# A hybrid attention and expert layer on one core: output products, down products, exponentials and two ups in another order

## Chip, cores and metric

The kernel runs on one core of a Trainium2 chip, in one launch. The metric is the device time of an execution in microseconds, from the first to the last instruction and what lies around it. Engines are TensorE (PE, its weight loads PEld), VectorE (DVE), ScalarE (ACT), GpSimd (POOL) and SyncE (SP), each with its own queue of instructions in program order; semaphores tie them together.

## The reference

Four layers are applied to x of shape (2, 512, 256), each as `x = x + layer(layernorm(x))`:

```python
x = x + attn_a(_layernorm(x), ...)   # 16 heads of 128, 4 key/value heads, causal, rotary, normalized q and k, gated, out @ w_o.T
x = x + ffn(_layernorm(x), ...)      # 64 experts, top 4, 32 slots each, and 2 shared experts of 256 hidden columns
x = x + attn_b(_layernorm(x), ...)   # 16 heads of 16, 4 key/value heads, causal, rotary, out @ Wo
x = x + ffn(_layernorm(x), ...)      # the same weights as the first ffn
```

The expert layer itself:

```python
xg = flat[tok_table]
y = einsum(silu(xg @ gate_w) * (xg @ up_w), down_w)
out = zeros.at[tok_table].add(y * w_table)
out = out + einsum(silu(flat @ sh_gate_w) * (flat @ sh_up_w), sh_down_w)
```

## The kernel before

The 1024 tokens lie as 8 tiles of 128 (`NT`), 4 for each batch entry (`ST`). Every engine has its own hand-written program in its block, and the order of the work is what stands there; nothing is planned by a scheduler. Semaphores count finished steps.

**Large attention.** `step(s, r)` on each engine runs a pipeline of 38 steps (`LAST`). In step r, TensorE does the scores of head r - 5 (L1457), the values of head r - 6 (L1471), and transposes the probabilities of head r - 5 (L1545); ScalarE copies the transposed probabilities into `pT` (L736). In the last steps the output product of a tile of 128 tokens is put between them, in two pieces: `project_early(n)` (L1420) sums twelve heads, `project_late(n)` (L1428) the last four, into one of three PSUM banks (`OUT_BANK`). VectorE then adds it to x (`add_output`, L952) and starts the layernorm of the next layer. `project_late` stands behind the values and ahead of `project_early` in steps 34 to 37.

**Expert layers.** `experts(l)` runs twice. The tokens are routed on VectorE and TensorE, and `tokens_ready` starts GpSimd: 16 gathers of 128 rows (L649), then 16 scatters of the experts' results to memory (L658), one for each group of four experts. TensorE runs a loop over 16 groups (`it`): transposes (L1826), gate and up (L1835), transposes of the hidden rows (L1843), down (L1852), each with a copy or activation on ScalarE and a product on VectorE between. Around it lie the two shared experts as 8 blocks of 512 columns (`HIDDEN`): gates (L1599) ahead of the loop with their Silu on ScalarE (`silu_shared`, L837), ups (L1792) with a product on VectorE (`product`, L1293), two ahead of the loop and six behind it. ScalarE also takes the exponentials of the router's logits (L852), which wait for VectorE's `shift`.

Behind the loop, for each of 8 tiles: TensorE's shared down product (L1864, into bank 4 + n % 4, so that it waits for the addition of tile n - 4 from the fifth on) and on top of it the fourth returned row (L1868). The returned rows come back from memory, issued by SP when all scatters have landed (L512). ScalarE scales the first row (L876), GpSimd adds it (L666), VectorE adds rows two and three (`add_rows`, L1347) and then the PSUM bank (`add_product`, L1354). The order on VectorE is add_rows(n + 1), add_product(n).

**Between the first expert layer and the small attention.** `ln_moments`, `ln_power` (GpSimd, L539) and `ln_apply` (L907) are the layernorm; `turn_xn(2, 0)` (L1389) transposes the first four tiles, `first_projected` (L1623) gives the first group of heads. ScalarE copies it (L744), GpSimd multiplies by the cosines (`by_cos`, L571), VectorE by the sines and adds (`first_rotated`, L1164 and L1168). Then come the splits on ScalarE (`part`, L776), `first_rest`, `first_thirds` and the transposes L1645.

## Time and profile before

| | |
|---|---|
| median of 3 runs | 744.15 us (743.03 to 746.19) |
| profiled execution | 746.31 us, its span 744.3 us |
| TensorE busy | 690.1 us (93%) |
| VectorE busy | 530.6 us (71%) |
| ScalarE busy | 336.8 us (45%) |
| GpSimd busy | 194.3 us (26%) |
| mean granted clock of TensorE | 0.985 |

The page gives busy times and shares of the span. The chain of work that ended last is followed back from the last instruction, and its pieces are listed in order of time: start, length, what. A timeline lists one engine's instructions, merged where they repeat: start, length, engine, line, operation, tiles, shapes and count, and in brackets the idle time just before it with what ended it. Durations of TensorE in a timeline overlap slightly with the next entry, as matmuls are pipelined; differences of starts are the exact measure. Times are from the start of the span.

### The profile page before, as it was taken

The numbers are of one execution on the slowest core, as the hardware profiler recorded it, in microseconds if no ns is written. First come the engines' busy times: TensorE is split into PE (matmuls) and PEld (weight loads), VectorE is DVE, ScalarE is ACT, GpSimd is POOL, SyncE is SP. The second block draws the span as 40 slices with busy tenths as digits, with TensorE's granted clock in tenths as the row PEclk, the third lists the DMA queues.
The fourth block names the chain that finished last, engine by engine and source line by source line (L and its number), as shares of the span: only waits on it lengthen the run. The fifth ranks groups of instructions, "written<-read, shape, count | busy, mean of one in ns | idle before, by whom it ended". The sixth has DMA issues, their size and how long they took to land.

```text
span 744.3 us, 11961 instructions
## 1 busy us (share of the span) xinstructions
PE 690.1 (93%) x3951; PEld 435.6 (59%) x3966; DVE 530.6 (71%) x1898; ACT 336.8 (45%) x911; POOL 194.3 (26%) x270
## 2 busy tenths in 40 slices
PE   5789999999999999999999989998889898997998
PEld 3446656565656565657777854447645555564447
DVE  5978888888888888883242555747687877575756
ACT  2655564556455645562230124422476755424421
POOL 1411011111111110110000014753555642204753
PEclk9999999999999999999999989999999999999999
DMA  8701000010000000000002992344000000151347
GB/s 315 268 1 44 29 1 1 1 44 29 1 0 1 30 0 1 1 1 1 0 1 57 417 394 89 101 157 140 1 1 3 1 2 2 57 226 50 101 134 227
DMA packets 25612, 54.51 MB, mean 73 GB/s; under 512 B 3280, under 2 KB 20816, under 8 KB 25040
## 3 DMA queue, kind: packets, MB, share of 16 engines
q1 hardware_dynamic: 22192, 44.71, 16.5%
q0 software_dynamic: 3360, 9.05, 3.8%
q8 instruction: 32, 0.52, 0.3%
q14 instruction: 28, 0.23, 0.1%
HBM read 46.08 MB, written 11.53 MB: 77 GB/s over the span
## 4 chain that ended last, share of the span: by engine, by line
PE 36%; DVE 30%; ACT 17%; POOL 7%; issue 7%; DMA 2%; another core or an unknown queue 0%; SPq 0%; POOLq 0%; DVEq 0%; ACTq 0%
ACT probs L712 7%; PE ps L1420 6%; ACT nq L700 6%; POOL hrs L554 4%; DVE ps L888 4%; DVE probs L1046 4%; DVE hst L985 3%; DVE qT L996 2%; PE ps L1599 2%; PE ps L1864 2%; PE ps L1704 2%; DVE oT L1053 2%; PE ps L1835 2%; PE ps L1852 2%; PE ps L1792 2%
## 5 line engine op out<-in xcount | busy, mean ns | idle before, releaser
L888 DVE CUSTOM_DVE_ANT_0 ps<-ps,maskb 128x512 f32<-128x512 f32 (+3 forms) x256 | 119.4, 519 | 63.5 <-PE ps L1457 46.5
L554 POOL TENSOR_TENSOR hrs<-hve,half 128x5 f32<-128x5 f32 x32 | 37.7, 1178 | 272.5 <-DVE hneg L1011 264.3
L1404 PE MATMUL ps<-w_qkv_a,xnT 128*128 128x512 f32 (+1 forms) x256 | 95.1, 499 | 3.8 <-ACT nq L700 3.2
L736 ACT COPY pT<-ps 128x512 f32<-128x512 f32 (+1 forms) x96 | 43.2, 522 | 115.7 <-PE ps L1545 115.7
L700 ACT ACTIVATE nq<-ps,hnm,hrs 128x128 f32<-128x128 f32 x160 | 59.4, 460 | 63.3 <-POOL hnm L556 58.9
L1457 PE MATMUL ps<-kT,qT 128*128 128x512 f32 (+3 forms) x256 | 74.6, 434 | 2.0 <-ACT pT L736 2.0
L1471 PE MATMUL ps<-pT,vA 128*128 128x512 f32 (+3 forms) x256 | 74.3, 433 | 1.4 <-ACT pT L736 1.4
L712 ACT ACTIVATE probs<-ps,negmax 128x512 f32<-128x512 f32 (+3 forms) x128 | 66.7, 560 | 8.1 <-DVE negmax L888 7.5
L1457 PEld LDWEIGHTS ps<-kT,qT 128*128 128x128 f32 x256 | 43.4, 190 | 40.4 <-issue 23.2
L1471 PEld LDWEIGHTS ps<-pT,vA 128*128 128x128 f32 x256 | 48.6, 190 | 28.7 <-issue 15.3
L1404 PEld LDWEIGHTS ps<-w_qkv_a,xnT 128*128 128x128 f32 x256 | 45.5, 196 | 26.2 <-issue 19.2
L1437 PE MATMUL ps<-xnT,w_gate 128*128 128x512 f32 x128 | 60.1, 593 | 0.0
L800 ACT ACTIVATE w_down<-ps 128x512 f32<-128x512 f32 (+1 forms) x96 | 44.2, 544 | 31.9 <-PE ps L1682 31.9
L1420 PE MATMUL ps<-w_o,oT 128*128 128x256 f32 x192 | 44.3, 390 | 2.2 <-ACT vA L721 2.2
L649 POOL DMA_INDIRECT xg<-xn_rows,token_of x32 | 33.1, 1033 | 45.4 <-DVE token_of L1279 36.2
L1420 PEld LDWEIGHTS ps<-w_o,oT 128*128 128x128 f32 x192 | 37.5, 196 | 7.7 <-issue 2.3
L1046 DVE TENSOR_SCALAR probs<-probs,rinv 128x128 f32<-128x128 f32 (+3 forms) x128 | 40.8, 382 | 1.1
L539 POOL TENSOR_TENSOR ln_rs<-ln_ve,half 128x4 f32<-128x4 f32 x8 | 8.8, 1106 | 124.3 <-DVE ln_ve L902 124.3
L1545 PE MATMUL ps<-ident,probs 128*128 128x128 f32 x320 | 41.3, 276 | 0.0
L1545 PEld LDWEIGHTS ps<-ident,probs 128*128 128x128 f32 x320 | 34.8, 140 | 6.3 <-DVE probs L1046 5.8
L609 POOL TENSOR_SCALAR_AFFINE_SELECT w_down<-w_down 128x256 f32<-128x256 f32 x64 | 24.6, 408 | 43.1 <-ACT w_down L800 42.6
L1681 PE MATMUL ps<-b_qkT 128*128 128x128 bf16 (+3 forms) x122 | 33.3, 301 | 1.4 <-ACT w_down L822 1.3
(197 smaller groups left out, 1309.6 us busy)
## 6 DMA issues: line engine op xcount, KB each, us to landing
w_down<-in_w_down SPq DMA_DIRECT2D x2, 4096.0 KB, 13.3
pair_rows<-in_zeros SPq DMA_DIRECT2D x4, 1024.0 KB, 17.4
rows<-pair_rows SPq DMA_DIRECT2D x8, 512.0 KB, 5.2
xg<-pair_rows SPq DMA_DIRECT2D x8, 512.0 KB, 8.7
w_qkv_a<-in_w_qkv SPq DMA_DIRECT2D x4, 768.0 KB, 6.0
w_gate<-in_w_gate SPq DMA_DIRECT2D x4, 512.0 KB, 3.5
w_o<-in_w_o SPq DMA_DIRECT2D x1, 2048.0 KB, 13.0
xn_rows<-xn SPq DMA_DIRECT2D x4, 512.0 KB, 3.4
```

Of the source, the lines that this page charges most:

```text
L554: pool.tensor_tensor(hrs[:], hve[:], half[:, 0:REP + 1], ALU.pow).then_inc(head_pow, 1)
L700: nc.scalar.activation(nq[:, h], src, ACT.Identity, bias=hnm[:, h:h + 1], scale=hrs[:, h:h + 1]).then_inc(norm_done, 1)
L712: op = nc.scalar.activation(probs[:, at:at + (i4 + 1) * P], wide[:, at:at + (i4 + 1) * P], ACT.Exp, bias=negmax[:, kp, i4:i4 + 1], scale=-1.0,
L800: nc.scalar.activation(bP[:, u % RING, a:a + w], wide[:, a:a + w], ACT.Exp, scale=SMALL_SCALE).then_inc(b_exp, 1)
L888: return dve.tensor_tensor_reduce(out=scores, in0=scores, in1=maskb[:, S - (i4 + 1) * P:], scale=-1.0, scalar=HUGE, op0=ALU.add, op1=ALU.m ...
L1046: dve.tensor_scalar(probs[:, at:at + (i4 + 1) * P], probs[:, at:at + (i4 + 1) * P], rinv[:, i4:i4 + 1], 0.5, ALU.mult, ALU.mult).then_inc( ...
L1404: mm = pe.matmul(dst, xnT[:, st, k, n * P:(n + 1) * P], w, start=(k == 0), stop=(k == KT - 1))
L1420: pe.matmul(ps[:, OUT_BANK[n % len(OUT_BANK)], 0:D], oT[:, 1 - n // ST, h, (n % ST) * P:(n % ST + 1) * P], wo[:, h], start=(h == 0), stop= ...
L1437: mm = pe.matmul(ps[:, gate_bank(k), :], wg[:, c, h * HD:(h + 1) * HD], xnT[:, st, c], start=(c == 0), stop=(c == KT - 1))
L1457: mm = pe.matmul(wide[:, at:at + (i4 + 1) * P], qT[:, st, h, i4 * P:(i4 + 1) * P], kT[:, st, 0:(i4 + 1) * P], start=True, stop=True)
L1471: mm = pe.matmul(ps[:, 7, j * P:S], vA[:, st, j], pT[:, TURNED_AT[j]:TURNED_AT[j] + S - j * P], start=(j == 0), stop=(j == ST - 1))
L1545: mm = pe.transpose(wide[:, at:at + P], probs[:, src:src + P], ident[:])
```

## The change

1. `project_late(n)` moves from its place behind the values (steps 34 to 37) to behind the transposes of the probabilities, one step earlier (steps 33 to 36).
2. On ScalarE the two exponentials of the router are issued ahead of the last shared Silu, in both layers; TensorE waits for that Silu ahead of the first group's gate and up instead of ahead of the loop.
3. In layer 1 the third and fourth up product move into the loop, behind the transposes of groups 0 and 1, with their product on VectorE; the banks of the ups change with it.
4. Down products run ahead of the returned rows: row 0 is added behind down 2, row 1 behind 3, row 2 behind 4, rows 3 and 4 behind 5, row 5 behind 6, rows 6 and 7 behind 7.
5. In layer 0 `turn_xn(2, 0)` goes behind down product 7 and ahead of rows 6 and 7, and `first_projected` behind all rows. VectorE does the moments ahead of `first_rotated`, which is now behind the last product; GpSimd does the power ahead of three memsets.

```diff
+        UPS_INSIDE = (2, 4)
+        ROWS_AFTER = ((), (), (0,), (1,), (2,), (3, 4), (5,), (6, 7))
-        UP_BANK = ((5, 7, 0, 1, 2, 3, 0, 1), (5, 4, 0, 1, 2, 3, 0, 1))
+        UP_BANK = ((5, 7, 0, 1, 2, 3, 0, 1), (5, 4, 5, 7, 0, 1, 2, 3))
...
                 by_cos(0)
+                ln_power(2, 1)
                 pool.memset(bv[:, :, :, BD:BD + 1], 1.0).then_inc(bv_zero, 1)
                 pool.memset(bv[:, :, :, BD + 1:], 0.0).then_inc(bv_zero, 1)
                 pool.memset(bz[:], 0.0).then_inc(bv_zero, 1)
-                ln_power(2, 1)
...
-                for c in range(1 if l == 0 else 4, HIDDEN):
+                for c in range(1 if l == 0 else 4, HIDDEN - 1):
                     silu_shared(l, c)
                 for h in range(2):
                     act.wait_ge(shifted, 2 * l + h + 1)
...
+                silu_shared(l, HIDDEN - 1)
...
                 for it in range(1, GROUPS + 3):
+                    if it <= 2 and UPS_FIRST + it - 1 < UPS_INSIDE[l]:
+                        product(UPS_FIRST + it - 1)
...
-                for c in range(UPS_FIRST, HIDDEN):
+                for c in range(UPS_INSIDE[l], HIDDEN):
                     product(c)
                 add_rows(0)
                 for n in range(NT):
                     if n + 1 < NT:
                         add_rows(n + 1)
-                    if l == 0 and n == NT - 1:
-                        first_rotated()
                     add_product(n)
...
                 if l == 0:
+                    ln_moments(2, 1)
+                    first_rotated()
                     first_rest()
-                    ln_moments(2, 1)
                     first_thirds()
                     ln_apply(2, 1)
...
-                if r >= LAST - ST:
-                    project_late(r - (LAST - ST))
                 if r >= TILES:
                     project_early(r - TILES)
...
                     mm.then_inc(p_turned, 1)
+                    if r >= TILES + 1:
+                        project_late(r - (TILES + 1))
...
-                    if c == UPS_FIRST:
+                    if UPS_FIRST <= c < UPS_INSIDE[l]:
+                        pe.wait_ge(sh_h, l * HIDDEN + 1)
+                    if c == UPS_INSIDE[l]:
                         pe.wait_ge(hg_done, 2 * (l + 1) * GROUPS)
-                    if c >= UPS_FIRST + 4:
+                    if c >= UPS_INSIDE[l] + 4:
                         pe.wait_ge(sh_h, l * HIDDEN + c - 3)
...
-                pe.wait_ge(sh_act, (l + 1) * HIDDEN)
+                pe.wait_ge(sh_act, (l + 1) * HIDDEN - 1)
...
+                    if it < 2 and UPS_FIRST + it < UPS_INSIDE[l]:
+                        up_mm_shared(UPS_FIRST + it)
                     if 1 <= it <= GROUPS:
                         g, u = it - 1, l * GROUPS + it - 1
                         pe.wait_ge(xgT_done, u + 1)
+                        if g == 0:
+                            pe.wait_ge(sh_act, (l + 1) * HIDDEN)
...
-                for n in range(NT):
+
+                def down_shared(n):
                     if n >= 4:
                         pe.wait_ge(x_added, (2 * l + 1) * NT + n - 3)
                     pe.wait_ge(sh_h, l * HIDDEN + (n // ST + 1) * FT)
...
+
+                def add_fourth_row(n):
                     pe.wait_ge(rows_in[n], (l + 1) * 16)
                     pe.wait_ge(weighted, l * NT + n + 1)
                     pe.matmul(ps[:, 4 + n % 4, 0:D], diag[:, n], row_buffer(n)[:, BY_PE], start=False, stop=True).then_inc(sd_mm, 1)
-                    if l == 0 and n == ST + 1:
+
+                for n in range(NT):
+                    down_shared(n)
+                    if l == 0 and n == NT - 1:
                         turn_xn(2, 0)
-                    if l == 0 and n == ST + 2:
-                        first_projected()
+                    for m in ROWS_AFTER[n]:
+                        add_fourth_row(m)
                 if l == 0:
+                    first_projected()
```

## Rows read from the trace of the kernel before

**Rows 1.** The page, its first line.

```profile
span 744.3 us, 11961 instructions
```

**Rows 2.** Chain that ended last, large attention's last steps: start us, us, what.

```profile
355.60 1.11 PE ps L1545 x10
357.37 2.43 PE ps L1457 x8
359.80 2.16 PE ps L1471 x8
361.95 1.73 PE ps L1428 x8
363.68 5.18 PE ps L1420 x24
...
396.50 1.36 ACT pT L736 x3
...
402.06 10.36 PE ps L1420 x48
```

**Rows 3.** Timeline of VectorE in one of these steps.

```profile
362.03 1.28 DVE L1046 TENSOR_SCALAR probs<-probs,rinv 128x128 f32<-128x128 f32 x4
```

**Rows 4.** Timeline of GpSimd: last scatter and first cosines, layer 0; a gather, layer 1.

```profile
493.90 0.98 POOL L658 DMA_INDIRECT pair_rows<-xg,pair_of  x1 [0.30 <-issue]
...
521.47 1.17 POOL L571 TENSOR_TENSOR b_t<-b_qkv_rows,b_cos 128x320 f32<-128x320 f32 x1 [8.02 <-ACT b_qkv_rows L744]
...
687.19 1.36 POOL L649 DMA_INDIRECT xg<-xn_rows,token_of  x1 [0.30 <-issue]
```

**Rows 5.** Timeline of TensorE at the end of layer 0.

```profile
500.15 0.70 PE L1868 MATMUL ps<-rows,xn 128*128 128x256 f32 x2 [1.46 <-DMA rows<-pair_rows]
...
513.67 1.75 PE L1389 MATMUL ps<-ident,xn 128*128 128x128 f32 x8 [2.03 <-DVE xn L907]
515.21 3.16 PE L1864 MATMUL ps<-w_sdown,hsh 128*128 128x256 f32 x8
...
518.64 0.20 PE L1621 MATMUL ps<-b_bias,ones 128*128 128x80 bf16 x1
```

**Rows 6.** Timeline of ScalarE: loop of layer 0, its end, end of layer 1.

```profile
458.58 1.28 ACT L864 ACT_TABLE_LOAD   x1
...
520.91 0.43 ACT L744 COPY b_qkv_rows<-ps 128x320 f32<-128x320 f32 x1 [4.86 <-PE ps L1623]
...
725.06 0.51 ACT L876 ACTIVATE rows<-rows,share 128x256 f32<-128x256 f32 x1 [8.42 <-DMA rows<-pair_rows]
...
737.02 0.51 ACT L876 ACTIVATE xg<-xg,share 128x256 f32<-128x256 f32 x1 [2.47 <-DMA xg<-pair_rows]
```

**Rows 7.** Timeline of VectorE at the end of layer 0.

```profile
504.17 0.41 DVE L1354 TENSOR_TENSOR x_res<-x_res,ps 128x256 f32<-128x256 f32 x1
...
516.21 0.99 DVE L1347 SCALAR_TENSOR_TENSOR x_res<-xg,share,x_res 128x256 f32<-128x256 f32 x2
...
522.68 0.49 DVE L1168 TENSOR_TENSOR b_t<-b_t 128x320 f32<-128x320 f32 x1 [0.75 <-POOL b_t L571]
```

**Rows 8.** Timeline of TensorE in layer 1: third group, ups behind the loop.

```profile
684.78 0.49 PE L1826 MATMUL ps<-ident,xg 128*128 128x128 f32 x2 [1.55 <-DMA xg<-xn_rows,token_of]
...
712.90 10.57 PE L1792 MATMUL ps<-xnT,w_sup 128*128 128x512 f32 x24
```

**Rows 9.** Timeline of VectorE at the end of layer 1.

```profile
729.55 0.41 DVE L1354 TENSOR_TENSOR x_res<-x_res,ps 128x256 f32<-128x256 f32 x1
...
740.93 0.42 DVE L1354 TENSOR_TENSOR x_res<-x_res,ps 128x256 f32<-128x256 f32 x1 [1.16 <-PE ps L1868]
```

**Rows 10.** Timeline of TensorE, two entries behind idle stretches in the large attention.

```profile
20.79 2.85 PE L1404 MATMUL ps<-w_qkv_a,xnT 128*128 128x512 f32 x8 [2.04 <-ACT nq L700]
...
335.64 7.11 PE L1420 MATMUL ps<-w_o,oT 128*128 128x256 f32 x24 [2.16 <-ACT vA L721]
```

**Rows 11.** Windows: busy PE, PEld, DVE, ACT, POOL, granted clock, DMA share, GB/s.

```profile
516.00:517.00 1.00, 1.00 (x4) 0.75 (x3) 0.96 (x3) 0.04 (x1) 0.00 (x0) 0.50 0.00 0
```

More of the change, by code:

```diff
@@ L1854, in experts @@
                         mm.then_inc(dn_mm, 1)
-                for c in range(UPS_FIRST, HIDDEN):
+                for c in range(UPS_INSIDE[l], HIDDEN):
                     up_mm_shared(c)
                 pe.wait_ge(yg_done, (l + 1) * GROUPS)
-                for n in range(NT):
+                def down_shared(n):
                     if n >= 4:
```

## Prediction

> **What bounds the kernel now.** I read the page for the span [rows 1], then the chain of work that ended last, in order of time, because it says which engine sets each stretch, and then the timelines of the engines around the places that the diff touches. The chain has four kinds of stretch here. From 355 to 427 us it is nearly all TensorE: the output products of the large attention are squeezed between transposes, scores and values, and the only pauses are waits for ScalarE's copies of pT [rows 2]. In each expert layer it runs over GpSimd, whose gathers and scatters follow each other without a gap until the last scatter [rows 4], then over the transfers of the returned rows. From 500 to 531 us it goes back and forth between VectorE, TensorE, ScalarE and GpSimd. At the very end it is TensorE again: the group loop, six up products, eight times down product plus fourth row.
>
> **Part 1, late output products behind the transposes.** In a step from 355.60 on, TensorE does ten transposes (1.11), eight scores (2.43), values (2.16), the late product (1.73) and the early one (5.18). That is 12.61 us of work; the next 0.66 us after the transposes is a wait for the first copy of pT, and the scores take 2.43 instead of 2.16 because the other copies hold them too. There are three such steps, and a fourth wait, for all three copies (1.36), ahead of the last values [rows 2]. With the late product (1.73) between transposes and scores, the copies (1.36) are done under it. Sum from the first transposes to the early product that starts at 402.06, which is 46.46 now: 1.11 + 1.73 + 3 x (2.16 + 2.16 + 5.18 + 1.11 + 1.73) + 2.16 = 42.02. **Gain 4.4 us.** What could be late instead: the normalized probabilities of a step are ready 5.9 us after its scores start (362.03 + 1.28 against 357.37) [rows 3], and the transposes will want them 9.5 us after, so they are not. The moved product also waits for the step's gated head on VectorE, which follows the normalizing at once and ends under the 1.11 us of transposes. The additions to x, and the banks that they free, come earlier. SP's queue starts its weight loads when the last gated head is done, 2.7 us earlier and not 4.4 (its late product no longer stands behind the last values); no engine waits for those loads in the profile, so I cost this at nothing. If their cover were gone it would cost the 1.7 us difference. Bounds: 3.3 (only the waits, 3 x 0.66 + 1.36) to 4.4, since 42.02 is all work and no pause is left.
>
> **Part 2, exponentials ahead of the last Silu, both layers.** The number of table loads stays: Exp, then Silu. The Silu table is then loaded before the groups arrive instead of at 458.58 inside the loop [rows 6]. This takes up to its 1.28 us out of TensorE's first turns of the loop. GpSimd does not notice: its 32 gathers and scatters, about 1.0 each with 0.30 between, run on from the tokens to 494.9 [rows 4], and the last group has left VectorE well ahead of its scatter. **Worth 0** here. The group copies queued behind the moved Silu start only when the first gather has landed, later than it ends. If that cover were gone, the Silu and its load would cost up to 1.9 us on TensorE, and still nothing on GpSimd.
>
> **Part 3, end of the first expert layer.** Returned rows set the pace: row 0 is there at 500.15 [rows 5], and VectorE is busy from 504.17 [rows 7] almost without a pause. TensorE now waits for row 0 after one down product; with three ahead it fills that wait. It then meets VectorE: the fifth down product needs the x of tile 0, added at 504.17 + 0.41, and I find TensorE idle 0.7 us there. From then on: down products 4 and 5 with row 2 to 508.5, rows 3 and 4 to 509.4, down 6 and row 5 to 511.5, down 7 to 513.25. The transposes start at 513.67 as now, since xn comes from VectorE, and end at 514.85. Behind them stand only rows 6 and 7 (0.43 each, two matmuls against the eight of 1.73), so the small attention's first projection starts at 515.7 instead of 518.64 [rows 5]: **2.9 us**. Its path is then copy, cosine product on GpSimd, sum on VectorE, as now from 518.64 to 522.68 = 4.0 us [rows 5, 6, 4, 7], so the sum comes at 519.75. VectorE has to be free by then: its two row additions end at 517.2 [rows 7], the two products with statistics (0.8 each) at 518.8, moments at 519.2, sine product at 519.65. It just is. The power on GpSimd goes ahead of three memsets, so these wait for VectorE's moments (519.2); ScalarE's value copies want them only after both splits of the first group, so 0. But of the 2.9 us some 1.4 is the slow clock in which down product 6 ran (3.16 for 1.73) [rows 5, 2, 11], and another execution need not have that fall. Bounds 1.5 and 2.9; I take **1.9**, nearer the low end, because the median run is 2.2 us faster than the profiled one.
>
> **Part 4, two ups inside loop two, and downs ahead, at the end.** The third group's rows reach TensorE only at 684.78, after a last wait of 1.55 us [rows 8]; two ups (two of six in 10.57 us, 1.75 each) fit there. TensorE leaves the loop some 0.3 us earlier and has four ups left: 719.5 instead of 723.4. Three downs take it to 724.7, row 0 comes at 725.06 [rows 6], down 3 and row 1 end at 727.65. Then down 4 needs tile 0 of x, which VectorE adds only at 729.55 + 0.41 [rows 9], because it adds the rows of tile 1 first, and those follow GpSimd and the transfers whatever TensorE does. So 2.35 us of the gain turn into a new wait. From 729.96: 4 x (1.73 + 0.43) plus the two rows held back, 0.86 = 9.5, to 739.5. VectorE is ready for the last product at 739.77, where it now waits 1.16 us [rows 9], the last row having come at 737.02 [rows 6]. **Gain 1.2 us** of 3.5 moved. Bounds -0.4 (clock, below) to 1.2.
>
> GpSimd's gathers share this stretch with two more products on VectorE. One gather took 1.36 instead of 1.00 [rows 4] while VectorE multiplied on chip memory; for two products the bound is 0 to 0.7 us on all returned rows; I take 0, as they read the accumulators on one side.
>
> **Sum.** 4.4 + 0 + 1.9 + 1.2 = 7.5 us. The profiled execution took 746.31 (span 744.3 and 2.0 around it) [rows 1]; the same gains with 2.9 for part 3 put it at 737.8. Against the median of 744.15 the forecast is **736.7 us**.
>
> **Rival 1, the clock falls in the new wait.** After idle stretches of 2.16 and 2.03 us TensorE went to the lower level: 12 early matmuls took 7.11 us instead of 5.18, and the granted clock was 0.50 around 516 [rows 10, 5, 11]. After 2.04 us at 20.79 and 1.46 at 500.15 nothing fell. The new idle of 2.35 us is longer than any of them. The two falls cost 7.11 - 5.18 = 1.9 and 3.16 - 1.73 = 1.4, so about 1.7 us on the 9.5: the last row then ends at 741.2, 0.4 later than now, and part 4 is -0.4: 744.15 - 4.4 - 1.9 + 0.4 = **738.3**. The Trainium skill (TensorE: Matmul & The Clock Gate, "HAM oscillation") states that waits between bursts of matmuls put the engine back to its lower clock and the next burst pays; the trace agrees at 335 and 513, and not at 20.79. [...]
>
> **Rival 2, part 1 is swallowed.** If the routing after 427 waits for something that does not move with TensorE (loads, table transfers), only 2.7 of the 4.4 arrive: 738.4; if also part 3 gives nothing, 740.3. Against it: from 402 to 427 the chain has no transfer.
>
> **Rival 3, it does not do what it says.** Rows held back make TensorE and VectorE take turns, so parts 3 and 4 give nothing: 744.15 - 4.4 = 739.8.
>
> **Rival 4, slower.** The same mechanism, strong: down n needs x of tile n-4, whose product needs row n-4, issued behind down n-2. If TensorE reaches down 4 after tile 0 is added, each of the last four tiles pays a round trip: down and row on TensorE (2.16), then row additions and product on VectorE (1.0 and 0.4) [rows 7] instead of 2.16 alone. That is 4 x 1.4 in two layers, +11.2, and 744.15 - 4.4 + 11.2 = **751.0**. It decides where TensorE comes to down 4 later than 504.6 and 730.0; I find it there at 503.9 and 727.65.
>
> **How the numbers follow.** Forecast 0.50, rival 1 0.30, rival 2 0.08, rival 3 0.10, rival 4 0.02. The range goes from 734.6 (parts 1, 3 and 4 at 4.4, 2.9 and 1.2, and 1 us for falls that the runs of after may miss) to 739.9, which takes in rivals 1 and 3 and most of rival 2. About 0.5% (3.7 us) is what can be told from no change: faster means below 740.4. Faster 0.92, same 0.06, slower 0.02.
>
> **What would show it.** Part 1: steps of 12.35 us from scores to scores, no wait for pT ahead of L1457, early product starting 4.4 us earlier. Part 3: first projection 2.9 us closer behind the last scatter, at a clock of 1.00. Part 4: one idle of about 2.3 us at down 4, released by VectorE, and the last product no longer waiting for L1868. Wrong would be: VectorE late for the first sum, a low clock in the last 12 us, or a longer path from last scatter to first row.

## The result: half of the forecast gain, and the profile after

The changed kernel takes 740.91 us (median of 8 runs, 737.79 to 741.89) where the kernel before, run beside it, takes 744.70 (8 runs, 743.03 to 747.82). The ratio is 0.9942, 95% interval 0.9924 to 0.996: a gain of 3.8 us, where 7.5 were forecast. The median lies above the upper end of the range, 739.9, and above the 740.4 below which the prediction would have said faster; that the gain is there is shown by the interval, which stays below 1. The profiled execution took 741.0 us, its span 739.0 against 744.3 [rows 1].

Part 1 first. The chain of work that ended last, in the large attention (start us, us, what):

```profile
354.85 1.09 PE ps L1547 x10
355.94 1.73 PE ps L1432 x8
357.67 2.16 PE ps L1461 x8
359.83 2.16 PE ps L1475 x8
361.98 5.18 PE ps L1424 x24
367.17 1.09 PE ps L1547 x10
...
391.80 1.09 PE ps L1547 x10
392.89 1.73 PE ps L1432 x8
394.62 2.16 PE ps L1475 x8
396.78 3.24 PE ps L1424 x15
```

Against [rows 2] the late product (L1432, 1.73) stands behind the transposes, the scores take 2.16 and not 2.43, and no wait for pT is left. A step is 12.32 us long. From the first transposes to the last early product it is 41.93 us, against 46.46.

The end of layer 0, timeline of TensorE:

```profile
498.24 1.99 PE L1875 MATMUL ps<-w_sdown,hsh 128*128 128x256 f32 x8 [0.75 <-DVE x_res L1359]
...
508.00 1.41 PE L1393 MATMUL ps<-ident,xn 128*128 128x128 f32 x8 [0.56 <-DVE xn L910]
...
510.11 0.20 PE L1625 MATMUL ps<-b_bias,ones 128*128 128x80 bf16 x1
...
518.70 1.29 PE L1649 MATMUL ps<-identb,b_stack 128*128 128x128 bf16 x20 [1.06 <-DVE b_stack L1186]
523.32 1.97 PE L1393 MATMUL ps<-ident,xn 128*128 128x128 f32 x8 [3.32 <-DVE b_qkT L1225]
```

GpSimd, the last scatter and then the first rotation's products and the second's:

```profile
487.50 0.98 POOL L660 DMA_INDIRECT pair_rows<-xg,pair_of  x1 [0.30 <-issue]
...
512.95 0.86 POOL L573 TENSOR_TENSOR b_t<-b_qkv_rows,b_cos 128x320 f32<-128x320 f32 x1 [5.15 <-ACT b_qkv_rows L746]
...
518.81 0.88 POOL L573 TENSOR_TENSOR b_t<-b_qkv_rows,b_cos 128x320 f32<-128x320 f32 x1 [2.73 <-ACT b_qkv_rows L753]
519.65 0.94 POOL L579 TENSOR_TENSOR b_t<-b_qkv_rows,b_sin 128x320 f32<-128x320 f32 x1
```

And VectorE, from the first sum (L1171) to the first maxima of the small attention (L891):

```profile
514.33 0.49 DVE L1171 TENSOR_TENSOR b_t<-b_t 128x320 f32<-128x320 f32 x1
...
518.57 3.17 DVE L910 TENSOR_SCALAR xn<-x_res,ln_mv,ln_rs 128x256 f32<-128x256 f32 x4
...
525.75 0.70 DVE L891 CUSTOM_DVE_ANT_0 ps<-ps,maskb 128x512 f32<-128x512 f32 x1 [2.49 <-PE ps L1669]
```

The first sum comes 8.35 us earlier than in [rows 7]; 4.53 and 1.96 of that are the stretches of parts 1 and 3, and 1.9 come from stretches that the change does not touch. But the first maxima come only 5.5 us earlier. In the kernel before the same two lines of the timeline of VectorE read:

```profile
526.92 1.38 DVE L907 TENSOR_SCALAR xn<-x_res,ln_mv,ln_rs 128x256 f32<-128x256 f32 x4
...
531.23 0.70 DVE L888 CUSTOM_DVE_ANT_0 ps<-ps,maskb 128x512 f32<-128x512 f32 x1 [1.40 <-remote]
```

The same four instructions on the same operands took 1.38 us there and 3.17 here, and the transposes behind them 1.97 where they took 1.09, at a granted clock of 0.50 (windows of the changed kernel, columns as in [rows 11]):

```profile
524.00:525.00 1.00, 1.00 (x7) 1.00 (x6) 0.00 (x0) 0.53 (x1) 0.00 (x0) 0.50 0.00 0
```

GpSimd's second-group products were at 528.35 in the kernel before, behind VectorE's line; here they run from 518.81, beside it.

The end of layer 1. ScalarE's first row, VectorE, and TensorE:

```profile
719.15 0.51 ACT L879 ACTIVATE rows<-rows,share 128x256 f32<-128x256 f32 x1 [8.63 <-DMA rows<-pair_rows]
```

```profile
723.66 0.41 DVE L1359 TENSOR_TENSOR x_res<-x_res,ps 128x256 f32<-128x256 f32 x1
...
728.27 0.42 DVE L1359 TENSOR_TENSOR x_res<-x_res,ps 128x256 f32<-128x256 f32 x1 [1.35 <-PE ps L1881]
...
735.18 0.85 DVE L1359 TENSOR_TENSOR x_res<-x_res,ps 128x256 f32<-128x256 f32 x2 [0.82 <-PE ps L1881]
```

```profile
713.74 5.34 PE L1875 MATMUL ps<-w_sdown,hsh 128*128 128x256 f32 x24
...
724.12 3.46 PE L1875 MATMUL ps<-w_sdown,hsh 128*128 128x256 f32 x8 [2.10 <-DVE x_res L1359]
```

The three downs stand ahead of row 0 and the idle at down 4 is there (2.10 us, forecast 2.35); with it came the lower clock, 3.46 us for a down product that takes 1.89 by these rows. VectorE then waits for TensorE three times, and from the first row to the end of the last product it is 16.88 us, against 16.29 before [rows 6, 9].

The whole span, as gains between the same points of the two profiles: 0.75 us ahead of step 33 (nothing of the change is there), 4.53 in the attention (part 1), 1.12 from there to the last scatter of layer 0, 0 to the first row, 1.96 to the first sum (part 3), **-2.87 to the first maxima**, 0.65 to the last scatter of layer 1, -0.22 to its first row, **-0.59 to the last product** (part 4): 5.3.

### The profile page after: what moved, and what is told of

It reads as the page before. It is cut to its first block, busy times and chain, and to the rows that moved or that the text cites. A ratio compares the mean times of both kernels' runs of the same rounds, so it can differ in the third digit from the quotient of the medians.

```text
span 739.0 us, 11978 instructions
## 1 busy us (share of the span) xinstructions
PE 692.0 (94%) x3966; PEld 435.5 (59%) x3966; DVE 531.6 (72%) x1898; ACT 336.7 (46%) x911; POOL 193.4 (26%) x270
## 4 chain that ended last, share of the span: by engine, by line
PE 34%; DVE 30%; ACT 17%; POOL 8%; issue 7%; DMA 3%; SPq 0%; POOLq 0%; DVEq 0%; ACTq 0%
ACT probs L714 7%; ACT nq L702 6%; PE ps L1424 6%; POOL hrs L556 4%; DVE probs L1049 4%; DVE ps L891 4%; DVE hst L988 3%; PE ps L1708 2%; DVE qT L999 2%; DVE oT L1056 2%; PE ps L1845 2%; PE ps L1603 2%; PE ps L1862 2%; ACT oT L691 2%; DMA rows<-pair_rows 2%
## 5 line engine op out<-in xcount | busy, mean ns | idle before, releaser
L891 DVE CUSTOM_DVE_ANT_0 ps<-ps,maskb 128x512 f32<-128x512 f32 (+3 forms) x256 | 119.3, 518 | 63.9 <-PE ps L1461 45.6
L1685 PE MATMUL ps<-b_qkT 128*128 128x512 bf16 (+3 forms) x128 | 35.5, 304 | 1.5 <-ACT w_down L824 1.4
```

Of the source, the lines that this page charges most:

```text
L891: return dve.tensor_tensor_reduce(out=scores, in0=scores, in1=maskb[:, S - (i4 + 1) * P:], scale=-1.0, scalar=HUGE, op0=ALU.add, op1=ALU.m ...
```

## The experiments

Each kernel ran beside the kernel before on the same chip; the medians of before were 745.83 us beside e1 to e4, 747.01 beside e5 to e8 and 745.16 beside e9 and e10, so it is the ratios that are to be compared, and medians only within one of these groups. The table gives stretches in us, each from two rows of one profiled execution, as above, so that the spans can stand apart from the medians (that of e2_held is the fastest of its six runs, that of e10_early_in_order the slowest): (a) first row to first sum in layer 0, (b) first sum to first maxima, (c) first row to the end of the last product in layer 1.

| kernel | ratio, interval | last scatter, layer 0 | a | b | c | span |
|---|---|---|---|---|---|---|
| before | 1 | 493.90 | 22.55 | 8.55 | 16.29 | 744.3 |
| after | 0.9942 (0.9924 to 0.996) | 487.50 | 20.59 | 11.42 | 16.88 | 739.0 |
| e1_late_only | 0.9925 (0.9896 to 0.9955) | 487.72 | 23.74 | 8.54 | 16.29 | 739.3 |
| e2_held | 0.9906 (0.9877 to 0.9935) | 486.23 | 19.82 | 8.54 | 14.75 | 732.3 |
| e3_in_order | 0.9914 (0.9887 to 0.9942) | 485.71 | 19.82 | 11.42 | 14.57 | 734.7 |
| e4_no_late | 1.0 (0.9981 to 1.0019) | 493.87 | 19.83 | 11.43 | 16.89 | 743.8 |
| e5_both | 0.9898 (0.9856 to 0.9939) | 488.08 | 19.83 | 8.55 | 15.52 | 735.0 |
| e6_ups_behind | 0.9914 (0.9889 to 0.9939) | 486.20 | 19.92 | 9.63 | 16.41 | 734.7 |
| e7_both_in_both | 0.9909 (0.9879 to 0.9938) | 487.49 | 20.70 | 9.90 | 15.50 | 736.7 |
| e8_late_exp | 0.9922 (0.9896 to 0.9948) | 487.89 | 20.95 | 8.54 | 16.57 | 738.8 |
| e9_apply_early | 0.989 (0.9868 to 0.9912) | 487.39 | 19.75 | 7.96 | 15.34 | 734.1 |
| e10_early_in_order | 0.9883 (0.9861 to 0.9906) | 487.49 | 20.52 | 7.95 | 15.71 | 736.4 |

**e1_late_only: part 1 alone.** The kernel before, with only the late products moved:

```diff
-                if r >= LAST - ST:
-                    project_late(r - (LAST - ST))
...
                     mm.then_inc(p_turned, 1)
+                    if r >= TILES + 1:
+                        project_late(r - (TILES + 1))
```

> Only the late output products are moved; everything else is as before. Theory (each part keeps what its own stretch shows): the stretch from the transposes at L1545 to the early product that now starts at 402.06 goes from 46.5 to 42.0 us, and nothing later gives it back, so the time is 4.4 us under before, about 740.2. It is then as fast as the whole change (740.9), because the other parts earn 2 us and lose them again. Rival (part 1 is swallowed later, by loads or the routing): only 2.7 us arrive, about 742, and the whole change owes at least 1 us to its other parts.

740.26 us (738.83 to 742.15, 6 runs), 5.6 us under before by the medians; forecast were 4.4. Part 1 alone gives as much as the whole change, within the intervals.

**e4_no_late: all but part 1.** The changed kernel with the same lines put back.

> The whole change without its first part: the late output products stand where they stood before. Theory (the rest earns about 2 us up to the first projection and gives back 3 between it and the first scores, and 0 to 1 in the last stretch): between 1 us faster and 1.5 us slower than before, about 744.5. Rival (the other parts are worth what was forecast, and part 1 was swallowed): 741.6, 3.1 us under before.

745.88 us (12 runs), ratio 1.0 within 0.2%, where about 744.5 was forecast. The other parts together are worth nothing that these runs can tell (0.2% is 1.4 us), though a is 2.7 us shorter than before: b is 2.9 longer and c 0.6. Both profiles without part 1 have the last scatter at 493.9, the ten with it at 485.7 to 488.1. That is 5.8 to 8.2 us and not 4.5: the starts of the steps differ by up to 2.4 us between executions, and in eight of those ten TensorE was at the lower clock for a shorter time in the routing stretch behind the attention (see the last section).

**e2_held: GpSimd's second-group products wait until VectorE has applied the moments.** The changed kernel with one wait more:

```diff
+                pool.wait_ge(xn_ready, 3 * NT)
                 by_sin(1, by_cos(1))
                 rotated(1)
```

> The whole change, but GpSimd waits ahead of the cosine products of the second group until VectorE has written all of xn (ln_apply of the second half). Theory (the two meet): in the changed kernel the four layernorm products took 3.17 us beside three GpSimd products, 1.38 us in the kernel before, where GpSimd came later. With the wait they take about 1.4 again, the first copy of the turned heads stands 1.8 us closer behind them, TensorE's wait ahead of the second transposes shrinks from 3.32 to about 1.5 us, its clock need not fall there, and the time is 1.8 to 3.0 us under the changed kernel: 738 to 739. Rival (VectorE is slow there for another reason, such as the values' copies or the early start itself): the four still take about 3 us and the time is the changed kernel's plus up to 1 us for the late GpSimd, 741 to 742.

738.56 us (734.44 to 740.06, 6 runs). The timelines of VectorE, GpSimd and TensorE of this kernel at the end of layer 0:

```profile
516.72 1.38 DVE L911 TENSOR_SCALAR xn<-x_res,ln_mv,ln_rs 128x256 f32<-128x256 f32 x4
```

```profile
518.18 0.86 POOL L573 TENSOR_TENSOR b_t<-b_qkv_rows,b_cos 128x320 f32<-128x320 f32 x1 [3.94 <-DVE xn L911]
```

```profile
519.68 1.09 PE L1394 MATMUL ps<-ident,xn 128*128 128x128 f32 x8 [1.53 <-DVE b_qkT L1226]
```

The line is back at 1.38, TensorE waits 1.53 instead of 3.32 and runs its transposes at full clock, and b is 8.54 again: all 2.9 us that part 3 had lost, though GpSimd now starts later against the first sum. So the loss comes from the two running together, and from the clock's fall behind it. The times alone would not show this: the interval of this kernel (0.9877 to 0.9935) still overlaps that of the changed kernel (0.9924 to 0.996).

**e3_in_order: rows and products in turn, in layer 1.** The changed kernel, where VectorE no longer adds the rows of tile n + 1 ahead of product n:

```diff
-                add_rows(0)
-                for n in range(NT):
-                    if n + 1 < NT:
-                        add_rows(n + 1)
-                    add_product(n)
+                for n in range(NT):
+                    add_rows(n)
+                    add_product(n)
```

> The whole change, but in the last layer VectorE takes each tile's product right behind that tile's rows instead of behind the next tile's. Theory (the new wait of 2.10 us at the fifth down product is for tile 0 of x, and the clock falls in it): tile 0 is added 2 us earlier, TensorE has no wait over 0.5 us behind the first row, eight matmuls take 1.89 there and not 3.46, and the end is set by the last row on VectorE: about 13.3 us from ScalarE's first scaling of a row to the last product instead of 16.9, so 3 to 3.5 us under the changed kernel, 737.5 to 738. Rival (the end is set by the rows' arrival through ScalarE and GpSimd anyway): the wait disappears but the time moves by less than 1 us.

738.85 us (736.74 to 740.36, 6 runs). The timeline of TensorE of this kernel at down 4:

```profile
720.17 1.99 PE L1879 MATMUL ps<-w_sdown,hsh 128*128 128x256 f32 x8
```

No wait is shown there any more and no lower clock (3.46 in the changed kernel), and c is 14.57, where 13.3 was forecast, with 737.5 to 738 for the median. But c fell to 14.75 in e2_held too, whose order in layer 1 is that of the changed kernel; its down 4 is

```profile
719.10 1.99 PE L1876 MATMUL ps<-w_sdown,hsh 128*128 128x256 f32 x8 [1.62 <-DVE x_res L1360]
```

Of the 2.1 us between 16.88 and 14.75, 1.5 are down 4 itself (3.46 against 1.99) and 0.5 the shorter idle. So most of the loss is the lower clock, and not VectorE's order as such. The 0.5 us are a second meeting of VectorE and GpSimd. VectorE adds the rows of tile 1 ahead of the product that down 4 waits for, and GpSimd adds the first row of tile 2 beside it. The timelines of both, of the changed kernel and then of e2_held:

```profile
722.25 1.48 DVE L1352 SCALAR_TENSOR_TENSOR x_res<-rows,share,x_res 128x256 f32<-128x256 f32 x2 [0.69 <-POOL x_res L668]
722.73 0.72 POOL L668 TENSOR_TENSOR x_res<-x_res,rows 128x256 f32<-128x256 f32 x1 [0.58 <-ACT rows L879]
```

```profile
717.71 1.00 DVE L1353 SCALAR_TENSOR_TENSOR x_res<-rows,share,x_res 128x256 f32<-128x256 f32 x2 [0.69 <-POOL x_res L669]
718.35 0.95 POOL L669 TENSOR_TENSOR x_res<-x_res,rows 128x256 f32<-128x256 f32 x1 [0.74 <-ACT rows L880]
```

In e2_held the third row came back 0.16 us later, and the wait fell to GpSimd (0.95 instead of 0.72) and not to VectorE. So in these profiles the return of a row decided whether the idle was 2.10 or 1.62 us, and no edit did; e9_apply_early, with the third row 0.9 us later, has 1.62 too, and e4_no_late, with 1.49 for VectorE's additions, 2.11. b stayed at 11.42 in e3_in_order: the two losses are independent.

**e5_both: both repairs.**

> The kernel after with both repairs: GpSimd's second-group products wait for all xn (held), and in layer 1 VectorE adds row n and product n in turn. My theory (what part 3 gained goes back between first sum and first maxima because VectorE's and GpSimd's work meet there, 3.17 instead of 1.38 us, and TensorE's following idle of 3.3 us lowers its clock; part 4 gives back at the round trip and the low clock at down 4): the two returns are independent, so their repairs add: the moments-applying line at 1.38, first maxima no more than 9.4 us behind the first sum (11.4 in the changed kernel), last product 14.6 us behind the first returned row (16.9). Span 738.3 - 2.0 - 2.2, about 735; median about 736.5, ratio 0.989. Rival (the repairs move the same microseconds, or the time behind them is set by gathers and transfers): the median stays at that of either alone, 738.5, ratio 0.991.

737.42 us (735.84 to 738.53, 6 runs), where about 736.5 was forecast. b is 8.55; c is 15.52 and not 14.6, because one returned row came a microsecond late. ScalarE's rows 4 and 5 of this kernel:

```profile
722.55 0.51 ACT L880 ACTIVATE xg<-xg,share 128x256 f32<-128x256 f32 x1 [1.00 <-DMA xg<-pair_rows]
725.06 0.51 ACT L880 ACTIVATE xg<-xg,share 128x256 f32<-128x256 f32 x1 [2.00 <-DMA xg<-pair_rows]
```

The rows usually come 1.5 us apart. The lowest median of the first eight kernels against its own before, but its interval overlaps those of e2 and e3: that the repairs add is seen in the profiles (b and c), not in the times.

**e6_ups_behind: both repairs, all six ups of layer 1 behind the loop again.**

```diff
-        UPS_INSIDE = (2, 4)
+        UPS_INSIDE = (2, 2)
-        UP_BANK = (..., (5, 4, 5, 7, 0, 1, 2, 3))
+        UP_BANK = (..., (5, 4, 0, 1, 2, 3, 0, 1))
```

> As the run with both repairs, but in layer 1 the two up products go back behind the loop (all six after it). It prices the two ups inside the loop. My theory: with row and product added in turn on VectorE, nothing waits at down 4 for long, so the ups show in full up to the pace of the returned rows: TensorE leaves its ups 3.5 us later against the last scatter (some 5.3 instead of 6.1 + 3.5 less), first row is there before the third down is done, and the last product comes 2 to 3.5 us later against the first row than in the run with both: 16.6 to 18.1 instead of 14.6. Median 1.5 to 3 us above that run. Rival (the tail is set by the returned rows and VectorE, as 0.43 us of room before the last product suggests): no difference, last product 14.6 behind the first row with either.

738.94 us (736.82 to 741.67, 12 runs) against 737.42, within the intervals. In the profile, TensorE took row 0 at 718.02, 2.7 us after it was weighted at 715.33, and c is 16.41: 0.9 us more than in e5_both with its late row, 1.8 more than in e3_in_order. The ups inside the loop are worth 0.9 to 1.8 us once the clock holds; I had 1.5 to 3 in time and 2 to 3.5 in c. This run gave something more. TensorE at the end of layer 0:

```profile
519.51 1.97 PE L1398 MATMUL ps<-ident,xn 128*128 128x128 f32 x8 [1.53 <-DVE b_qkT L1226]
```

The same idle, 1.53 us, as in e2_held, where the transposes took 1.09, and here they took 1.97 at a granted clock of 0.50, with b at 9.63 instead of 8.54. That prices the lower clock by itself, 1.1 us, and leaves 1.8 of the 2.9 for VectorE's longer line (3.17 - 1.38).

**e7_both_in_both: rows and products in turn in layer 0 too.**

> As the run with both repairs, but VectorE adds row n and product n in turn in layer 0 too. In layer 0 the first sum of the small attention came 20.6 us behind the first returned row in the changed kernel (514.33 against 493.74). My theory: there the tail is set by TensorE's projections behind the transposes and by GpSimd's cosine product, not by the fifth down's wait of 0.75 us, so at most 0.75 us is gained: first sum 19.8 to 20.6 behind the first row, median as the run with both or up to 0.8 lower. Rival (VectorE's order costs as much as in layer 1, 2.2 us): first sum 18.4 behind the first row. Third case: rows come later than products, VectorE stalls on them in turn, and the first sum comes later, up to 1 us.

738.86 us (736.9 to 741.08, 10 runs). a is 20.70 against 19.83: the third case of the expectation. The first projection comes earlier (14.7 us behind the first row, 15.6 in e5_both) but VectorE, which stalls for each row in turn, is late for the sum. b is 9.90 although GpSimd is held: TensorE's transposes behind a wait of 2.79 us for VectorE's b_stack ran at a granted clock of 0.50 and took 2.31 us instead of 1.29. The 1.4 us between the medians of this kernel and e5_both are within the noise (736.9 to 741.08 against 735.84 to 738.53).

**e8_late_exp: parts 1 and 2 alone.** e1_late_only with the last Silu behind the exponentials, and TensorE's wait for it moved as in the change:

```diff
-                for c in range(1 if l == 0 else 4, HIDDEN):
+                for c in range(1 if l == 0 else 4, HIDDEN - 1):
...
                     ... ACT.Exp).then_inc(ex_done, 1)
+                silu_shared(l, HIDDEN - 1)
```

> The kernel before with the late output products behind the transposes and the exponentials ahead of the last Silu in both layers, nothing else: against the run with the late products alone it prices part 2. My theory: worth 0 in time; the Silu table's load leaves the group loop, TensorE's first turns are up to 1.3 us earlier, and the last scatter stays where GpSimd's chain of gathers and scatters puts it (487.7 in the run with the late products alone, within the 1 to 2 us by which the clock in the routing stretch moves it). Median as that run, 740.3, within 1 us. Rival: the exponentials open the routing, so what waits for them (gathers, then scatters) comes earlier by the Silu and its table load, 1.3 to 1.9 us per layer: last scatter of layer 0 at about 486, median about 737.5.

739.53 us (738.06 to 741.98, 12 runs), ratio 0.9922 against 0.9925: worth 0. ScalarE around the last Silu, of this kernel:

```profile
447.42 0.67 ACT L852 ACTIVATE ex<-lg 128x256 f32<-128x256 f32 x1 [1.32 <-DVE lg L1128]
448.11 1.28 ACT L837 ACT_TABLE_LOAD   x1
449.40 0.60 ACT L837 ACTIVATE hsh<-ps 128x512 f32<-128x512 f32 x1
```

The table load is out of the loop, and the last scatter stays at 487.9. This profile also shows the order of before at the end of layer 0 without a fall of the clock: a is 20.95. Part 3 shortens a by 1.1 us (to 19.83, as in e4_no_late and e5_both) where the clock holds in both, and by 2.7 to 3.9 against before and e1, where it fell.

**e9_apply_early: move VectorE's line, not GpSimd's products.** The changed kernel with one line of VectorE earlier:

```diff
                     first_rest()
+                    ln_apply(2, 1)
                     first_thirds()
-                    ln_apply(2, 1)
```

> The kernel after with one line of VectorE's order changed: the moments are applied to the second half of x (L910) between the rest and the thirds of the first rotation, not behind the thirds. GpSimd's order and waits stay as they are, so this tells whether the 3.17 us come from what runs beside it. My theory: in the changed kernel VectorE waits 1.22 us there for ScalarE (516.53 to 517.75), the power of GpSimd is ready by 515.1, and GpSimd's only work between 515 and 518.8 is three memsets that end at 516.1; so the line takes 1.38, the thirds are 0.2 us later, and the copies to b_qkT follow them at once, 3 us earlier than now. First maxima 8.4 us behind the first sum or a little less, against 11.42 (and 8.54 with GpSimd held back, where the 1.38 still stood in the path: 7.2 at best if TensorE's clock stays up). Median about 738. Rival (3.17 is the price of this line on operands that TensorE, ScalarE or the accumulators touch, wherever it stands): it takes 3.17 in the new place too, the thirds come 1.9 later, and first sum to first maxima stays above 10; median 741.

736.62 us (734.89 to 737.63, 6 runs), where about 738 was forecast. The interval of the ratio, 0.9868 to 0.9912, lies wholly below that of the changed kernel. The line alone in the trace (one row for the line: engine, operation, count, then min, median and max in ns, first and last start), first of the changed kernel, then of this one:

```profile
L910 DVE TENSOR_SCALAR xn<-x_res,ln_mv,ln_rs x4: 405/962/1077, 518.6 to 520.7; 128x256 f32<-128x256 f32 x4
```

```profile
L910 DVE TENSOR_SCALAR xn<-x_res,ln_mv,ln_rs x4: 406/406/407, 515.4 to 516.4; 128x256 f32<-128x256 f32 x4
```

One instruction took 405 ns in the changed kernel and the others up to 1077 ns, about as long as the products of GpSimd that ran beside them (0.88 and 0.94). In the new place, where GpSimd has nothing to do (its last memset ends at 515.05, its products start at 517.79), all four take 406. The timelines of VectorE and GpSimd of this kernel:

```profile
513.30 0.49 DVE L1171 TENSOR_TENSOR b_t<-b_t 128x320 f32<-128x320 f32 x1
...
515.43 1.38 DVE L910 TENSOR_SCALAR xn<-x_res,ln_mv,ln_rs 128x256 f32<-128x256 f32 x4
...
521.26 0.70 DVE L891 CUSTOM_DVE_ANT_0 ps<-ps,maskb 128x512 f32<-128x512 f32 x1 [1.41 <-remote]
```

```profile
514.54 0.51 POOL L618 MEMSET b_z<- 128x512 bf16 x1
517.79 0.86 POOL L573 TENSOR_TENSOR b_t<-b_qkv_rows,b_cos 128x320 f32<-128x320 f32 x1 [2.73 <-ACT b_qkv_rows L753]
```

b is 7.96, 3.5 us under the changed kernel's and 0.6 under before's, since the line now stands in a wait of VectorE for ScalarE. The expectation had 8.4 or a little less, and 7.2 at best. The rival, that 3.17 is the line's own price, falls.

**e10_early_in_order: the same, with rows and products in turn in layer 1.**

> The same, and in layer 1 VectorE adds row n and product n in turn. My theory: the repairs add, and this one costs GpSimd nothing. First sum to first maxima 7.2 to 8.4, first returned row to last product 14.6 to 15.5; span 739.0 - 3.0 to 4.2 - 1.4 to 2.3, so 732.5 to 734.6; median about 736, ratio about 0.988. Rival (what comes back there is lost again before the last scatter, to the waits of the small attention): stretch from first maxima to last scatter of layer 1 over 189, median as the kernel with GpSimd held back and rows in turn, 737.4 or above.

736.28 us (734.75 to 738.45, 6 runs), the lowest ratio of all, 0.9883; about 736 was forecast. Against e9 no difference can be told. b is 7.95. c is 15.71, longer than forecast (15.34 in e9), with ScalarE's row 6 arriving after a wait of 2.46 us instead of 1.00. In these profiles the order on VectorE is worth something only where the clock would fall otherwise. First maxima to last scatter of layer 1 is 188.12 (187.06 in the changed kernel), so 1.1 of the 3.5 us that b gained did not arrive at the end of that stretch in this execution; the rival's bound of 189 is not reached. But this stretch goes from 186.35 (e4_no_late) to 189.25 (e8_late_exp) in the twelve profiles, so the 1.1 cannot be put down to the edit.

## Why the prediction was wrong, step by step

**What bounds the kernel.** The chain's four kinds of stretch were read rightly, and the stretches 355 to 427 and 500 to 531 are where the time moved.

**Part 1: right.** 4.4 forecast, 4.53 in the profile, steps of 12.32 against 12.35. Rival 2, that it is swallowed, falls: e1 gives 5.6 by the medians. The 1.1 that came on top up to the last scatter goes with the clock's shorter fall (last section), which I had not in the sum; whether part 1 has to do with it is open.

**Part 2: right, 0.** e8 against e1.

**Part 3: the step that failed.** The forecast followed the path to the first sum and booked what it found there. To that point the size holds against this profile of before: a fell by 1.96 here and by 2.6 to 2.7 in e2 to e6, between the bounds of 1.5 and 2.9. The low bound stood for an execution without the clock's fall, and there it was too high: e8_late_exp shows 1.1. The first projection is 2.13 us closer to the last scatter, not 2.9, since the third returned row came 4.15 us behind the first and not 3.42 as in the kernel before, and all later rows with it. ScalarE at that row, changed kernel:

```profile
497.89 0.51 ACT L879 ACTIVATE rows<-rows,share 128x256 f32<-128x256 f32 x1 [2.17 <-DMA rows<-pair_rows]
```

So xn was 0.7 us later than forecast, and TensorE waited 0.56 for it. But the sum is not the end of the path. 4.2 us further on VectorE applies the moments to the second half of x, and TensorE waits for the copies behind that. Part 3 takes a down product out from between the two sets of projections, so GpSimd's second-group products come 4.5 us behind the first sum, where they came 5.7 behind it (528.35 - 522.68): onto that line, where before they came just behind it. e2_held and e9_apply_early show that this makes 3.17 us out of 1.38, and e6_ups_behind that the idle which it ends in costs another 1.1 in clock when the clock falls. The sum "4.4 + 0 + 1.9 + 1.2" should have read -0.9 for this term. The prediction checked what the three memsets on GpSimd would wait for, and the products queued behind them not.

The Trainium skill (SBUF — State Buffer, "SBUF: two separate sides") states that VectorE and GpSimd share a pair of ports as an exclusive lock, which the one that starts first holds for its whole instruction while the other blocks fully; VectorE's side of it is an instruction in a mode that uses two ports, or one with two inputs in SBUF against an instruction of GpSimd that reads SBUF. The trace agrees: 406 ns alone, up to 1077 beside GpSimd's products, and these hardly longer themselves (0.88 against 0.86), while at down 4 it was GpSimd that paid in e2_held (0.95 against 0.72). The pattern stood in the trace of before, where row additions of two took 1.34 and more beside GpSimd's additions and 0.99 without [rows 7]; timeline of VectorE, end of layer 1, kernel before:

```profile
731.48 1.34 DVE L1347 SCALAR_TENSOR_TENSOR x_res<-rows,share,x_res 128x256 f32<-128x256 f32 x2
...
736.41 1.00 DVE L1347 SCALAR_TENSOR_TENSOR x_res<-xg,share,x_res 128x256 f32<-128x256 f32 x2
```

I named the collision only for a gather (1.36 instead of 1.00, [rows 4]), as something that VectorE does to GpSimd, and took 0.

**Part 4: rival 1 came.** The new idle at down 4 is 2.10 us (forecast 2.35) and TensorE went to the lower level behind it (granted clock 0.50 from 725 to 727), as rival 1 had it at a chance of 0.30: part 4 is -0.59 in the profile (rival 1: -0.4). In e4_no_late it fell again behind 2.11 us; behind 1.62 in e2_held and e9_apply_early it did not, and c was 14.75 and 15.34, 1.5 and 0.9 us under before. So the forecast of 1.2 was about right for the order of the work, and what failed is that it took the clock as held. The claim that the last product would no longer wait for TensorE was wrong with it: it waited 0.82, and in e2_held and e9_apply_early not at all. (The row at 335.64, from which the fall was priced, counts 24 matmuls and not 12.)

**Rival 3** (parts 3 and 4 worth nothing, 739.8) named the right result, but its cause holds for one part at most: what took part 3's gain is between VectorE and GpSimd. At down 4 of layer 1 TensorE and VectorE did wait for each other, and the lower clock behind that wait cost the most. **Rival 4**, slower by round trips, did not come in the changed kernel, whose down products beyond the fifth do not wait for x.

The two terms that failed (-0.9 for 1.9, -0.6 for 1.2) make 4.6 us of the sum. For the profiled execution, where part 3 stood at 2.9, they make 5.6, and 2.4 came back: 1.1 in the routing, 0.75 ahead of step 33, 0.65 in the small attention and its routing, 0.1 in part 1, less 0.2 between the last scatter of layer 1 and its first row. That leaves the 3.2 us by which it lies above 737.8. The median lies 4.2 above 736.7. With VectorE's line moved (e9) the kernel is at 736.6, at a median of before of 745.16.

## What to carry to other kernels

When work moves earlier, follow its path past the first point that gains: the gain counts only where it is still there when all engines meet again, and the engines that come earlier now run beside other work. List what VectorE and GpSimd will do at the same time, in both directions, and put VectorE's instruction into one of its own waits for ScalarE rather than beside GpSimd's products. A new idle of TensorE on the path is to be priced with the lower clock behind it, not at its length alone. And a stretch of a microsecond that hangs on returning rows is to be read in more than one execution.

## What the runs showed of the hardware beyond that

**How long TensorE idled just before does not by itself tell whether its clock falls.** It fell behind 3.32 and 2.10 us in the changed kernel and behind 1.53 in e6_ups_behind; it did not behind 1.53 in e2_held and e5_both. Behind 2.00 in e8_late_exp it did not either, at the very transposes where it fell behind 2.03 in the kernel before [rows 5]; the timeline of TensorE of e8_late_exp:

```profile
507.70 1.41 PE L1390 MATMUL ps<-ident,xn 128*128 128x128 f32 x8 [2.00 <-DVE xn L908]
508.94 1.89 PE L1867 MATMUL ps<-w_sdown,hsh 128*128 128x256 f32 x8
```

**A fall does not always last as long.** Behind the attention TensorE fell in every profile at the transposes that follow a wait of 1.73 us. In the changed kernel, e1 and e9 the four matmuls of the shared gate that come next took 2.5 to 2.9 us and the router's 1.89; in e7_both_in_both, with the same work in the same order:

```profile
428.60 3.62 PE L1602 MATMUL ps<-xnT,w_sgate 128*128 128x512 f32 x4
432.01 2.26 PE L1569 MATMUL ps<-w_router,xnT 128*128 128x64 f32 x16
```

From the early product that starts at 402.06 in the kernel before (396.78 in the changed one) to the first gather it was 51.4 to 51.5 us in e7 and e10, as in before and e4, and 50.0 to 50.4 in the others: 1.0 to 1.5 us that no part of the change accounts for. What sets it was not tried.
